# Score products of a chunked head-attention kernel take their weights from a contiguous copy of the keys

## The diff under test

GpSimd copies `Kd` into a new buffer `Kc` of 16 groups by 128 columns, once for each of the first 14 chunks (`KCN = NX - 2`), and the score products of those chunks load their weights from `Kc[.., g, :]` instead of `Kd[.., g::16]`. The moving operand stays `Qd[.., g::16]`. `Kd` may now be overwritten when the copy is done (`kc_out`), and `Kc` when the scores of the chunk before are done; the queries' `head_split` gets the `at_SB` wait that the keys' had. `Kc` lies in the memory of `FCa[2]`, so the load of that piece waits for the last scores that use the copy.

```diff
+    Kc = at("Kc", 0, [128, 16, 128], BF16, extra=FB + 20480)
...
+    KCN = NX - 2
...
                     s.wait_ge(kq_out, 8 * c + 4)
-                    if c > 0:
+                    if 0 < c <= KCN:
+                        s.wait_ge(kc_out, c)
+                    elif c > KCN:
                         s.wait_ge(at_SB, 4 * c)
                     head_split(Kd, Kst, kd_in)
...
                     s.wait_ge(kq_out, 8 * c + 8)
+                    if c > 0:
+                        s.wait_ge(at_SB, 4 * c)
                     head_split(Qd, Qst, qd_in)
...
+            def key_copy(c):
+                g.wait_ge(kd_in, 64 * (c + 1))
+                if c > 0:
+                    g.wait_ge(at_SB, 4 * c)
+                g.tensor_copy(out=Kc[:, :, :], in_=Kd[:, :].rearrange("p (n g) -> p g n", g=16)
+                              ).then_inc(kc_out, 1)
...
                 if c == NX - 3:
                     g.wait_ge(row_st, 32)
                     fca_piece(0)
+                if 0 <= c < KCN:
+                    key_copy(c)
                 if c == NX - 2:
                     fca_piece(1)
+                    g.wait_ge(at_SB, 4 * KCN)
                     fca_piece(2)
...
                 if st == 0:
-                    t.wait_ge(kd_in, 64 * (c + 1))
+                    if c < KCN:
+                        t.wait_ge(kc_out, c + 1)
+                    else:
+                        t.wait_ge(kd_in, 64 * (c + 1))
                     t.wait_ge(qd_in, 64 * (c + 1))
...
-                                      lhsT=Kd[64 * th:64 * th + 64, g::16],
+                                      lhsT=(Kc[64 * th:64 * th + 64, g, :] if c < KCN else
+                                            Kd[64 * th:64 * th + 64, g::16]),
                                       rhs=Qd[64 * th:64 * th + 64, g::16],
```

More of the change, by code:

```diff
@@ L238, in build_nc @@
     kq_mm = sem("kq_mm"); kq_act = sem("kq_act"); kq_out = sem("kq_out")
+    kc_out = sem("kc_out")
     kd_in = sem("kd_in"); qd_in = sem("qd_in")
```

## The computation

```python
h = layernorm(x) * (1 + ca) + sa
xn = layernorm(h)
q, k, v = (xn @ W.T + b for each)          # reshaped to 16 heads of 64
q = elu(q) + 1;  k = elu(k) + 1
kv    = einsum('bhnd,bhne->bnde', k, v)    # per token, summed over heads
qkv   = einsum('bhnd,bnde->bhne', q, kv)
qk    = einsum('bhnd,bnd->bhn', q, k.sum(over heads))
attn  = (qkv / qk) @ o_w.T + o_b
# then residual, layer norm, GELU MLP, and a quantized gated MLP
```

## Baseline

| What | Value |
|---|---|
| Median of 3 runs (lowest, highest) | 3026.51 us (2859.54, 3229.47) |
| Profiled execution, own time | 2865.07 us |
| Profiled execution, span (slowest core) | 2863.5 us |
| TensorE busy | 2757.0 us, 96% |
| VectorE busy | 1966.8 us, 69% |
| ScalarE busy | 1361.2 us, 48% |
| GpSimd busy | 515.4 us, 18% |

### Profiler output for the unedited kernel

How to read it: one execution, slowest core, us unless ns; L and a number is a source line. 1 busy time by engine, 2 the same in 40 slices (tenths; PEclk the granted TensorE clock), 3 DMA queues, 4 the chain that set the end, 5 groups by cost and what they waited for, 6 DMA issues and landing times.

```text
span 2863.5 us, 53148 instructions; the slowest of 8 cores (2842.4 to 2863.5 us)
## 1 busy us (share of the span) xinstructions
PE 2757.0 (96%) x16602; PEld 1551.7 (54%) x16602; DVE 1966.8 (69%) x3335; ACT 1361.2 (48%) x2285; POOL 515.4 (18%) x548
## 2 busy tenths in 40 slices
PE   5799999899899999999999999999999999999999
PEld 2466666556566667667666544444444444444444
DVE  3488888875566656567666477777777777666565
ACT  1556666564233233323333357777766555633331
POOL 1011111110000000000000245456454443100000
PEclk8999999999999999999999999999999999999999
DMA  9777777576766666466556613333321113645453
GB/s 229 144 182 180 184 184 181 136 158 176 254 190 185 188 200 192 140 177 203 173 165 182 249 56 100 97 118 96 100 87 40 49 52 89 166 127 130 130 133 92
DMA packets 433821, 423.41 MB, mean 148 GB/s; under 512 B 268932, under 2 KB 314116, under 8 KB 431752
## 3 DMA queue, kind: packets, MB, share of 16 engines
q1 hardware_dynamic: 423560, 394.84, 47.8%
q0 software_dynamic: 9984, 25.17, 5.5%
HBM read 303.77 MB, written 108.02 MB: 144 GB/s over the span
## 4 chain that ended last, share of the span: by engine, by line
PE 76%; DMA 8%; DVE 6%; issue 4%; ACT 3%; SPq 2%; DVEq 0%; POOL 0%; ACTq 0%; POOLq 0%
PE P L1332 14%; PE P L1339 14%; PE P L1128 12%; PE P L1224 11%; PE P L1281 11%; PE P L1158 5%; PE P L1110 3%; PE P L1169 2%; DMA prep<-dT 2%; DMA prep<-uT 2%; PE P L1070 2%; DMA Wq<-qT 1%; DMA wm<-wmod 1%; DMA gring<-wmod 1%; ACT Eb L2231 1%
## 5 line engine op out<-in xcount | busy, mean ns | idle before, releaser
L1224 PE MATMUL P<-PJ,hid 128*128 128x512 bf16 x2048 | 449.9, 379 | 1.3 <-ACT hid L2298 1.3
L2298 ACT ACTIVATE hid<-P,fcb_s 128x256 bf16<-128x256 f32 x512 | 214.8, 471 | 444.8 <-PE P L1128 444.8
L1339 PE MATMUL P<-D,Ap 128*128 128x512 fp8e4 x1792 | 387.0, 379 | 0.0
L1224 PEld LDWEIGHTS P<-PJ,hid 128*128 128x128 bf16 x2048 | 199.1, 98 | 234.7 <-issue 3.8
L1339 PEld LDWEIGHTS P<-D,Ap 128*128 128x128 f16 x1792 | 175.3, 98 | 211.6 <-issue 0.4
L874 POOL TENSOR_TENSOR va<-mv,epsc 128x1 f32<-128x1 f32 x96 | 29.3, 305 | 1361.1 <-DVE mv L1475 870.8
L1281 PE MATMUL P<-G,S 128*128 128x512 fp8e4 x1024 | 241.9, 379 | 5.8 <-DVE S L1880 5.8
L1128 PE MATMUL P<-xn2T,FCa 128*128 128x256 bf16 x2048 | 228.6, 274 | 8.4 <-DVE x2r L1797 7.9
L1332 PE MATMUL P<-Uw,XA 128*128 128x512 fp8e4 x1024 | 231.5, 379 | 0.0
L1332 PE MATMUL P<-Uw,XB 128*128 128x512 fp8e4 x1024 | 231.5, 379 | 0.0
L1128 PE MATMUL P<-xn2T,FCb 128*128 128x256 bf16 x2048 | 226.8, 273 | 0.0
(11 more groups left out here) (173 smaller groups left out, 4446.2 us busy)
## 6 DMA issues: line engine op xcount, KB each, us to landing
prep<-gT SPq DMA_DIRECT2D x128, 256.0 KB, 3.4
prep<-uT SPq DMA_DIRECT2D x128, 256.0 KB, 3.3
x1r<-scr_x SPq DMA_DIRECT2D x64, 512.0 KB, 4.2
xr<-x SPq DMA_DIRECT2D x32, 512.0 KB, 5.0
scr_x<-hb SPq DMA_DIRECT2D x32, 512.0 KB, 3.6
x2r<-scr_x SPq DMA_DIRECT2D x32, 512.0 KB, 6.3
xp<-x SPq DMA_DIRECT2D x32, 512.0 KB, 7.0
scr_x<-xp SPq DMA_DIRECT2D x32, 512.0 KB, 3.8
```

The lines of the kernel that those rows point to most:

```text
L1224: mm = t.matmul(out=bank[:], lhsT=hid[:, (kc + 16) % 32, 128 * j:128 * (j + 1)], rhs=PJ[:, kc, 512 * n:512 * (n + 1)], start=(kc == first) ...
L1339: mm = t.matmul(out=bank[:], lhsT=lhs[:, m, :], rhs=rhs[:, m, :], start=(first and m == 0), stop=(m == 15), skip_group_check=not first)
L2298: a.activation(out=hid[:, (oc + 16) % 32, :], in_=bank[:, CX * b:CX * b + CX], func=AF.Gelu, bias=fcb[:, oc:oc + 1]).then_inc(gelu_out, 1)
```

## Timing with the edit

New time over old: 1.0074, so slower.

Over 22 runs of each kernel the changed one took 2893.33 us (median; lowest 2859.14) and the one before 2862.57 us (lowest 2855.31). Some executions in these medians were disturbed by a lower clock on one die; the ratio leaves them out: 1.0074, 95% interval 1.0047 to 1.0101. By this ratio the change made the kernel slower by about 0.7%, 21 us; the medians are 31 us apart, and the changed kernel's lies above the predicted range. The profiled execution took 2896.59 us, its span is 2895.1 us.

What follows compares the result with a forecast made beforehand. The prediction took TensorE, busy nine tenths or more in the attention stage, as the bound. From the profiled 2865 us it took off 8 and predicted 2857 us, range 2825 to 2885.

Steps and rivals of the forecast that it cites:

- TensorE is nine tenths busy in this stage, so what a score step gives up goes to the end.: Attention stage: TensorE busy nine tenths or more, so time saved in 56 of 64 score steps reaches the end almost whole.
- The moving side sets the pace, the loads hide; 2 to 11 us saved.: Score steps: strided queries set the pace, only the first load and perhaps following ones shorten, 0.04 to 0.2 us x 56.
- The copy takes about 5 us.: GpSimd, each of 14 chunks: copying 2048 elements a partition, estimated at about 5 us from 1269 ns for 512 elements.
- The copy begins after slot 12 of the chunk's 16 slots and is wanted some 15 us later, so it stays off the path.: GpSimd's copy: begins after slot 12, wanted in slot 4 of the next chunk, some 15 us later, so off the path.
- It may slow VectorE a little where both run: 0 to 6 us in all.: VectorE beside GpSimd's copy: a little slowing where both run, allowed at 0 to 6 us in all.
- The earlier key transfer frees the keys' source `Kst` sooner, worth a few us.: Key transfer: sent earlier, it frees Kst sooner, worth a few us at most.
- The strongest way to a slower end: a copy over 10 us delays the 1/std behind it, 2920 us.: GpSimd: copy over 10 us delays next chunk's 1/std, VectorE stalls, TensorE loses 4 us a chunk, 56 us: 2920 us.

## Looking back

### Why the prediction was wrong

The prediction was 2857 us, within 2825 to 2885, no difference over 2%. The kernel took 2893.33 us in the median, and 1.0074 times the time before (1.0047 to 1.0101). The difference is below 2%, but it is a slowdown clear of noise where 8 us were to be saved.

**Main cause.** GpSimd's copy of the keys (3.9 us, once for each of 14 chunks) holds up VectorE's last elu step on the queries of the chunk (`Qst<-Eb,Rb`, an instruction that reads two tensors from SBUF, the on-chip memory) whenever it starts just ahead of it: the step took up to 4.4 us instead of 0.69, and over 3 us 41 times over the eight cores of the profiled execution. The core with 11 such steps had a span of 2895.1 us, the one with none 2848.4. With the copy moved behind that step and nothing else changed the kernel took 2865.58 us, beside 2865.69 of the kernel before, a ratio of 0.9999 (0.9987 to 1.0011); with an idle copy of the same size put just ahead of that step in the kernel before it took 2906.91 us, a ratio of 1.0151 (1.0134 to 1.0169); with the same idle copy just behind the step it took 2867.67 us, 1.0007 (0.9997 to 1.0018).

This is what the Trainium skill states in "SBUF — State Buffer", section "Who interferes with whom": "A DVE instruction with two SBUF inputs contends with a GpSimd instruction that reads SBUF" (DVE is VectorE). The section calls this contention an exclusive lock and has the order of issue decide who blocks. The trace agrees: the held step that was looked at in the timeline ended 0.55 us after the copy's end, while VectorE instructions with one SBUF input ran through another copy at 0.67 to 0.69 us.

**The steps, one by one.**

- *TensorE is nine tenths busy in this stage, so what a score step gives up goes to the end.* Not shown. In the page before, TensorE's digit is 7 and 8 in two of the nine slices of the stage, so there was some idle time. The score steps gave up 4 us per core, but with the copy out of the way the total was 0.9999 of before; saving and small new costs lie within the interval. The other direction held where it was looked at: in one chunk VectorE was held for 3.5 us, TensorE then waited 3.1 us in three places, and lost about 1.4 us more at a lowered clock.
- *The moving side sets the pace, the loads hide; 2 to 11 us saved.* Held in size. The load fell from 150 to 104 ns, the product from 420 to 403, a score step of eight products from 1.15 to 1.08 us: 0.07 x 56 = 4 us. The queries' stride was not changed in any run, so that it sets the pace stays an inference.
- *The copy takes about 5 us.* It took 3.9 us.
- *The copy begins after slot 12 of the chunk's 16 slots and is wanted some 15 us later, so it stays off the path.* As a producer it did: TensorE waited for it once in the slowest core, 1.4 us. But its start is not set by slot 12. It waits for the keys to land, and those land at about the time of the last elu step.
- *It may slow VectorE a little where both run: 0 to 6 us in all.* **This is the step that failed.** The term was priced as a small share of the overlap, while it depends on the kind of instruction: a VectorE step with one SBUF input lost nothing measurable, one with two lost all that was left of the copy. That was 34.7 us on the 56 query steps of the slowest core from 150 to 1150 us, and nothing on the query steps of the fastest core, where seven key steps were held instead (6.6 us in all) and cost no visible time. And a kernel on eight cores is timed by its slowest: in the profiled execution four cores had 8 to 11 held last steps, the others 0 to 2. In three of the 22 executions no core was over 2862 us and the kernel took 2859.14, 2859.95 and 2862.89 us; that few steps were held in them is likely, but they were not traced.
- *The earlier key transfer frees the keys' source `Kst` sooner, worth a few us.* Not seen. In the trace before, VectorE's idle time ahead of the key steps on the slowest core, 12.4 us, was all for ScalarE and none for `Kst` to come free. With the earlier transfers alone, without the copy, the ratio was 1.0032 (0.999 to 1.0074), so a small loss is not excluded; there the keys took 9.7 us to land instead of 2.5.
- *The strongest way to a slower end: a copy over 10 us delays the 1/std behind it, 2920 us.* Right in that VectorE's fixed order passes a stall on to TensorE, though 4 us a chunk were reckoned and with the idle copy ahead of the step the kernel lost 41 us over 14 chunks, 3 us each. Wrong in what stalls it: the copy was short, and the wait was inside a VectorE instruction, where no semaphore shows it. In the profile it appears only as a longer mean (688 to 1308 ns) in a busy row.

Left open: what makes the last piece of the keys land some 12 or 15 us after the first is issued. The cast transfers are issued 0.6 us after it in nearly every chunk on hit and spared cores alike, and no run changed them.

### What to carry to other kernels

Before work is given to GpSimd, list the VectorE instructions that can run at the same moment and mark those with two SBUF inputs; here each such step that started inside the copy stood still until the copy was over. How much that costs depends on the place: on one core the held key steps cost nothing that the span shows, while held last query steps went to TensorE. If VectorE's order feeds TensorE, give the GpSimd instruction a start by semaphore behind the marked ones, not by the arrival of data: one added wait took back the 0.7%. When cores that do the same work differ in span, compare the mean duration of each VectorE row on the slowest and the fastest core; here such a wait was counted as busy time of the waiting instruction.

### What the runs showed of the hardware

- A held instruction is recorded as running: the same 128x512 bf16 step is 0.69 us or up to 4.4 us long, and in the run with the copy always 0.9 us ahead it was 3.53 us in chunk after chunk.
- The hold goes by the kind of instruction. Over the eight cores of the changed kernel's trace, 70 elu steps (two SBUF inputs) started inside a copy and all ended 0.55 to 0.6 us after it; one f32 step of 128x1024 with two SBUF inputs (`hb<-xr,mv,g`, once, on core 2) took 4.90 us instead of 1.28. Steps with a PSUM and an SBUF input took 0.67 to 0.70 us inside a copy (`hb<-P,hb`, 55 of them), or 1.08 us inside and 1.04 outside (`amidB<-P,rec`, medians).
- In this trace a stall of TensorE cost more than its length: after waits of 0.39 and 0.85 us, and during one of 1.90 us (to 432.99), the granted clock fell, to 0.66 in the mean from 432 to 437 us, and eight products took 3.27 us instead of 1.89.
- A GpSimd copy of 2048 bf16 elements a partition with a stride of 32 bytes took 3.9 us, 1.9 ns an element; a two-input f32 instruction of 512 elements 1.27 us, 2.5 ns an element.
